# A bias added one stage earlier, and the routing's ten small loads put into one

## The chip, the cores and the metric

The kernel runs on one core of one Trainium2 chip. The metric is the device time of one execution in microseconds (us), median of the runs of one kernel on the same chip. A profile is one such execution; its span, from the first to the last instruction, is slightly shorter than its device time.

## The reference, cut to what matters

Two layers over x of 2 x 1024 tokens and 256 features (D). Each of the four steps adds its result to x and works on a layer norm of x:

```
x = x + gated_slot_attention(layernorm(x))      # 16 heads, 64 slots: "abc" stage
x = x + (fp8(xn, x_scale) @ fp8(W, w_scale).T + bias)   # "fp8" stage, scales from the maxima of |xn| and |W|
x = x + window_attention(layernorm(x))          # 16 heads, window of 64, rotary: "window" stage
xn = layernorm(x)                               # "tail" stage from here
task   = softmax(gelu(mean(xn) @ te_W1.T + te_b1) @ te_W2.T + te_b2)
logits = xn @ Wr.T + 0.5 * (task @ affinity.T)
chosen = top_k(logits + router_bias, 4)         # 4 of 64 experts for each token
x = x + sum(chosen experts, weighted) + 2 shared experts
```

The bias has one value for each of the 256 output features and is the same for all tokens.

## The kernel before

x stays in on-chip memory as X, 16 tiles (NT) of 128 tokens x 256 features. Stages follow each other with a barrier of all engines between them, and within a stage each engine has its own program, in an order written out by hand, with semaphores for what it needs of the others.

**abc stage.** 4 groups of 4 heads, and in each group 16 steps (8 chunks of 128 tokens, the two sequences in turn, slots b = 0 and 1). `step(H, b, ...)` exists once for each engine; TensorE's part is the longest in most steps. In the last group the X tile of a finished chunk is final, so its norm is made at once: VectorE measures it, GpSimd's `rstd_out` (lines 800 and 804) makes the factor, VectorE's `norm_out` (line 629) writes `out_n`, and line 634 takes its maximum. In GpSimd's step, `rstd_out` stands behind the sum `esum` (line 814), `e_low` (line 793) and `chunk` (lines 781, 782), and ahead of `esum_lo` (line 823), which TensorE's prefix sums use (line 354). SyncE loads weights for the next group, then zeroes `xs`, then loads `f_wt` and `f_bias`, the weights and bias of the fp8 stage.

**fp8 stage.** VectorE finds the scales (lines 942 to 952), quantises the weights (lines 966, 958, 961, 963, 971), then groups of 4 tiles: `add_magic` is the three operations of lines 958, 961 and 963. ScalarE scales the input (line 1041), GpSimd makes the quantised `q` (line 929), TensorE transposes it (line 1005) and multiplies (line 1029), and VectorE adds the product to X (line 979, `add_tile`) and measures the tile. At the start of the stage, ahead of its first `q`, GpSimd adds the bias to all 16 tiles of X (line 923); `add_tile` waits for `biased`.

**tail stage.** SyncE issues its loads in order on one queue: seven small ones (Wr, te_W1, te_b1, te_W2, te_b2, affinity, router_bias), the three 512 KB parts `sW` of the shared experts' weights, four tables, the 32 KB `home`, and 8 MB of expert weights `wgu`. TensorE turns 16 tiles of `xn` (line 1867), and between tiles 3 and 4 does the first small matmul of the task gate (line 1884), which waits for six of the small loads by one semaphore, `te_in` at 96. ScalarE copies each turned tile to `xh` (line 2042), VectorE makes the low part `xl` (line 2152). The task gate goes on with a Gelu (line 2049), an Exp (line 2056), and at last `dom_bias` (line 2175), which starts VectorE's chain of the top four (`biased` 2179, `top` 2182, `rest` 2186, `chosen` 2188) and of the places of tokens. When the places of one sequence are there, GpSimd starts to send rows of `xn` to `xs` by 64 indirect transfers (line 1804); on the other engines the shared experts run beside them in 16 units: `up_part` (line 1845), tanh (2073), two products (2258, 2264), `h_hi` and `h_lo` (2077, 2272) and `e_down` (1857). Their weights are split in a high part by ScalarE (line 2064) and a low part by GpSimd (line 1796). At the end 32 groups of expert blocks run (lines 1969, 1981, 2001), and the rows are sent to `ys` and merged.

## Time and profile before

| | |
|---|---|
| device time, three runs | 2049.28, 2048.61, 2039.79 us, median 2048.61 |
| profiled execution, device time | 2047.14 us |
| its span | 2045.3 us |
| busy: TensorE (PE), its weight loads (PEld) | 1780.9 us (87%), 1504.8 us (74%) |
| busy: VectorE (DVE) | 1311.9 us (64%) |
| busy: ScalarE (ACT), GpSimd (POOL) | 803.3 us (39%), 799.7 us (39%) |
| mean granted TensorE clock | 0.924 of full |

The shares are means over all stages. The fp8 stage lies from about 924 us to 965 us of the span, the tail's routing from 1566 us to 1605 us, the sending of rows from 1605 us to 1688 us.

### The profile page before, as it was taken

The page shows a single profiled execution, that of the slowest core. Times are in us where ns is not written, and L with a number is a line of the kernel's source. Part 1 is how long each engine was busy: PE and PEld are TensorE (multiplying, and loading weights), DVE is VectorE, ACT ScalarE, POOL GpSimd, SP SyncE. Part 2 cuts the span into 40 slices and gives each one's busy share as a digit, 9 for nine tenths or more (in the row PEclk, how much of TensorE's full clock was granted, in tenths as well). Part 3 has the DMA queues.
Part 4 walks back from the last instruction along what each step waited for, and adds up shares of the span by engine and source line. Part 5 has one row for each costly group of instructions (what it writes and reads, how often), then busy time and mean ns, then how long its engine had stood idle before and what let it go on. Part 6 is the DMA issues. An engine that isn't in the chain of part 4 may idle for free. (4 is left out here: it accounts for less than half of the span.)

```text
span 2045.3 us, 39346 instructions
## 1 busy us (share of the span) xinstructions
PE 1780.9 (87%) x14392; PEld 1504.8 (74%) x14393; DVE 1311.9 (64%) x2649; ACT 803.3 (39%) x1961; POOL 799.7 (39%) x1082
## 2 busy tenths in 40 slices
PE   5999999999999999983899999999996718688784
PEld 3888888888888888861688888888875516576673
DVE  6777787777777788867766666666764507333334
ACT  3444444444444444422455555555553202122221
POOL 3333433344333543435624334234431670245551
PEclk9999999999999999985999999999997858878886
DMA  2100010002950000001200101000002421644425
GB/s 92 47 0 0 0 48 0 0 0 78 311 11 0 1 1 0 0 1 36 74 2 1 43 2 43 2 1 1 2 2 91 174 106 24 183 130 145 149 100 228
DMA packets 73151, 108.76 MB, mean 53 GB/s; under 512 B 25052, under 2 KB 53916, under 8 KB 72124
## 3 DMA queue, kind: packets, MB, share of 16 engines
q1 hardware_dynamic: 62700, 77.51, 13.3%
q0 software_dynamic: 9168, 25.31, 3.2%
q10 hardware_dynamic: 1152, 4.19, 0.5%
q8 instruction: 82, 1.34, 0.3%
q14 instruction: 49, 0.40, 0.1%
HBM read 62.30 MB, written 44.96 MB: 52 GB/s over the span
## 5 line engine op out<-in xcount | busy, mean ns | idle before, releaser
L1812 POOL DMA_INDIRECT ys<-rows_yb,dest x127 | 121.8, 959 | 201.6 <-ACT rows_yb L2106 170.0
L839 POOL TENSOR_TENSOR a_ms<-a_ms,a_esq 128x4 f32<-128x4 f32 x64 | 14.2, 222 | 446.5 <-DVE a_ms L733 446.5
L1338 ACT ACTIVATE b_prob<-b_sc,b_nmax 128x128 f32<-128x128 f32 x256 | 99.7, 391 | 144.6 <-DVE b_nmax L1429 144.6
L1424 DVE SCALAR_TENSOR_TENSOR b_sc<-b_ps_s,window_mask 128x512 f32<-128x512 f32 x64 | 44.2, 691 | 123.2 <-PE b_ps_s L1217 123.2
L2001 PE MATMUL t_ps<-t_wd,rows_hT 64*128 x256 | 79.5, 461 | 44.2 <-ACT rows_hT L2099 33.7
L1191 PE MATMUL b_ps_u<-xh,b_w_hi 128*128 128x512 f32 x256 | 113.4, 443 | 3.7 <-DVE b_rope L1416 2.7
L602 DVE RECIPROCAL a_rz<-a_ps_sz 128x256 f32<-128x256 f32 x64 | 112.4, 1757 | 3.2 <-PE a_ps_sz L350 3.2
L561 ACT ACTIVATE a_sq<-a_ps_og 128x512 f32<-128x512 f32 x64 | 38.2, 597 | 176.6 <-PE a_ps_og L456 161.2
L1516 POOL TENSOR_TENSOR b_Q<-b_rope 128x512 f32<-128x512 f32 x32 | 41.1, 1285 | 161.7 <-DVE b_rope L1416 161.7
L707 DVE TENSOR_TENSOR a_mix_m<-a_ps_av,square_consts 128x512 f32<-128x512 f32 x64 | 44.3, 692 | 90.4 <-PE a_ps_av L436 90.4
L1191 PE MATMUL b_ps_u<-xl,b_w_hi 128*128 128x512 f32 x256 | 101.5, 396 | 0.0
L1191 PE MATMUL b_ps_u<-xh,b_w_lo 128*128 128x512 f32 x256 | 101.0, 395 | 0.0
L2001 PEld LDWEIGHTS t_ps<-t_wd,rows_hT 64*128 64x128 f32 x256 | 55.0, 226 | 59.2 <-issue 50.2
L1415 DVE TENSOR_TENSOR b_rope<-b_ps_u,rope_cos 128x512 f32<-128x512 f32 x128 | 86.8, 679 | 7.6 <-PE b_ps_u L1191 4.0
L1416 DVE TENSOR_TENSOR b_rope<-b_ps_u,rope_sin 128x512 f32<-128x512 f32 x128 | 87.3, 682 | 0.0
L1981 PEld LDWEIGHTS t_ps<-wgu_all,rows_xT 128*128 128x128 f32 x512 | 72.2, 225 | 14.8 <-issue 14.8
L1981 PE MATMUL t_ps<-wgu_all,rows_xT 128*128 x512 | 78.9, 317 | 2.0 <-DVE rows_xT L2290 2.0
L1256 PE MATMUL b_ps_y<-b_wo_hi,b_oT_hi 128*128 128x256 f32 x256 | 72.9, 285 | 5.6 <-DVE X L1448 4.4
L380 PE MATMUL a_ps_t<-a_wo_hi,a_oT_hi 128*128 128x256 f32 x256 | 73.7, 288 | 1.4 <-DVE a_oT_lo L612 1.4
L495 ACT COPY a_qk<-a_ps_qk 128x512 f32<-128x512 f32 x64 | 37.5, 587 | 92.0 <-PE a_ps_qk L333 92.0
L1804 POOL DMA_INDIRECT xs<-xn_all,place x64 | 63.0, 985 | 26.9 <-issue 19.2
L696 DVE TENSOR_TENSOR a_w<-a_prob,a_rz 128x256 f32<-128x256 f32 x64 | 44.1, 690 | 45.8 <-ACT a_prob L546 45.8
(352 smaller groups left out, 6111.9 us busy)
## 6 DMA issues: line engine op xcount, KB each, us to landing
xs<-a_zeros SPq DMA_DIRECT2D x32, 528.0 KB, 14.6
xn_all<-xs SPq DMA_DIRECT2D x32, 528.0 KB
wgu_all<-wgu SPq DMA_DIRECT2D x4, 2048.0 KB, 14.8
b_w_raw<-Wb SPq DMA_DIRECT2D x12, 512.0 KB, 5.3
wgu_all<-ys ACTq DMA_DIRECT2D x8, 512.0 KB, 12.1
wgu_all<-ys SPq DMA_DIRECT2D x8, 512.0 KB, 12.1
X<-x SPq DMA_DIRECT2D x2, 1024.0 KB, 7.0
a_w_raw<-Wv SPq DMA_DIRECT2D x4, 512.0 KB, 6.2
```

The lines of the kernel that those rows point to most:

```text
L380: last = nc.tensor.matmul(ps_t[:, 0:D], x[:, b, h, :], w[:, h, :], start=(h == 0 and i == 0), stop=(h == GH - 1 and i == 2))
L602: nc.vector.reciprocal(rz[:, b, :], ps_sz[:, GQ:2 * GQ]).then_inc(c["rz_out"], 1)
L707: nc.vector.tensor_tensor(pairs(mix_m[:, b, :, :]), ps_as, tri.unsqueeze(1).unsqueeze(1).broadcast_to([P, 2, 2, P]), ALU.mult).then_inc(c[ ...
L1191: last = nc.tensor.matmul(ps_u[:, c, :], w[:, k, cols], x[:, k, tokens(U)], start=(k == 0 and i == 0), stop=(k == KD - 1 and i == 2))
L1256: last = nc.tensor.matmul(ps_y[:, 0:D], x[:, h, :], w[:, g % 2, h, :], start=(h == 0 and i == 0), stop=(h == GH - 1 and i == 2))
L1338: last = nc.scalar.activation(prob[:, n % 2, h, :], sc[:, h % 2, h // 2, :], ACT.Exp, bias=nmax[:, at:at + 1], accum_out=den[:, n % 2, 0, ...
L1415: nc.vector.tensor_tensor(rope[:, U % 2, c, 0, :], ps_u[:, c, :], cos[:, at], ALU.mult)
L1416: nc.vector.tensor_tensor(rope[:, U % 2, c, 1, :], ps_u[:, c, :], sin[:, at], ALU.mult)\
L1804: pool.indirect_dma_start(xs, bass.IndirectOffsetOnAxis(ap=place[:, t, k:k + 1], axis=0), xn[:, t, :], None).then_inc(sent, 16)
L1812: pool.indirect_dma_start(ys, bass.IndirectOffsetOnAxis(ap=dest[:, i % HOMES, j:j + 1], axis=0), yb[:, i % YR, j // 2, j % 2, :], None).th ...
L1981: last = nc.tensor.matmul(ps_h[:, i % 2, j, :], xT[:, i % 2, j // 2, c:c + P], wgu[:, k * P:E_ * D][:, ds(e[j], P)], start=(k == 0), stop= ...
L2001: last = nc.tensor.matmul(ps_y[:, j // 2, j % 2, :], hT[:, i % 2, j, :], wd[:, ds(e[j], D)], start=True, stop=True)
```

## The change

Three edits. First, the bias is added within the abc stage: a helper `bias_out` on GpSimd adds it to a tile of X one step after the tile's norm was made, and the loop over 16 tiles at the start of the fp8 stage goes, with `add_tile`'s wait for it. Two of the 16 additions stand at the very end of GpSimd's abc program. `f_wt` and `f_bias` are loaded ahead of the zeroing of `xs`. Second, the ten small operands of the routing (the seven above and three tables) are packed by the host's layout code into one array `route`, 128 rows of 666 values, and come in one load with one semaphore; `own`, `home` and `wgu` follow the shared weights sooner. Third, ScalarE's three high copies of the shared experts' weights are taken from behind the last logits copy and spread between the copies of turned tiles.

```diff
@@ abc stage, SyncE
+            sp.dma_start(f_wt[:], A["f_w"].rearrange("(k p) d -> p k d", p=P)).then_inc(f_in, 16)
+            sp.dma_start(f_bias[:], A["f_bias"].unsqueeze(0).broadcast_to([P, D])).then_inc(f_in, 16)
             sp.wait_ge(cleared, 1)
...
-            sp.dma_start(f_wt[:], A["f_w"].rearrange("(k p) d -> p k d", p=P)).then_inc(f_in, 16)
-            sp.dma_start(f_bias[:], A["f_bias"].unsqueeze(0).broadcast_to([P, D])).then_inc(f_in, 16)
             sp.wait_ge(f_in, 32)
@@ abc stage, GpSimd
+            def bias_out(G, tile):
+
+                pool.wait_ge(c["out_norm"], done(G - LAST))
+                nc.gpsimd.tensor_tensor(X[:, tile, :], X[:, tile, :], f_bias[:], ALU.add)
...
                 if tile_two is not None:
                     rstd_out(H - 2, tile_two)
+                if tile_three is not None:
+                    bias_out(H - 3, tile_three)
                 pool.wait_ge(c["esum_hi"], done(H))
...
             rstd_out(NG * STEPS - 2, CH - 1)
+            bias_out(NG * STEPS - 3, 2 * CH - 2)
             rstd_out(NG * STEPS - 1, 2 * CH - 1)
+            bias_out(NG * STEPS - 2, CH - 1)
+            bias_out(NG * STEPS - 1, 2 * CH - 1)
@@ fp8 stage
             nc.gpsimd.tensor_copy(ident_b[:], ident).then_inc(const, 1)
-            with pool.Fori(0, NT) as t:
-                xt = X[:, ds(t, 1), :].rearrange("p a d -> p (a d)")
-                nc.gpsimd.tensor_tensor(xt, xt, bias[:], ALU.add).then_inc(biased, 1)
...
                 dve.wait_ge(product, t + 1)
-                dve.wait_ge(biased, t + 1)
@@ tail stage, SyncE
-            sp.dma_start(wr[:], A["Wr"].rearrange("(k p) e -> p k e", p=P)).then_inc(wr_in, 16)
-            sp.dma_start(w1[:], A["te_W1"].rearrange("(k p) e -> p k e", p=P)).then_inc(te_in, 16)
...
-            sp.dma_start(rbias[:], A["router_bias"].unsqueeze(0).broadcast_to([P, E_])).then_inc(te_in, 16)
+            sp.dma_start(small_raw[:], A["route"]).then_inc(small_in, 16)
             for j in range(3):
                 sp.dma_start(raw[:, j, :], A["sW"][j, :, :]).then_inc(raw_in, 16)
-            for table, n in ((cum, "cum"), (steps, "steps"), (number, "number"), (own, "own")):
-                sp.dma_start(table[:], A[n]).then_inc(tables_in, 16)
+            sp.dma_start(own[:], A["own"]).then_inc(tables_in, 16)
@@ tail stage, TensorE, ScalarE and VectorE
-            pe.wait_ge(te_in, 96)
+            pe.wait_ge(small_in, 16)
...
+            def shared_high(j):
+                act.wait_ge(raw_in, 48)
+                nc.scalar.copy(s_hi[:, j, :], raw[:, j, :]).then_inc(shared_hi, 1)
...
             for t in range(8, 12):
                 x_copy_high(t)
+            shared_high(0)
             act.wait_ge(exp_t, 1)
             nc.scalar.activation(task[:, 2, :], task[:, 1, :], ACT.Exp).then_inc(exp_t, 1)
             logits_copy(1)
             for t in range(12, 16):
                 x_copy_high(t)
+            shared_high(1)
             logits_copy(2)
+            shared_high(2)
             logits_copy(3)
-            act.wait_ge(raw_in, 48)
-            for j in range(3):
-                nc.scalar.copy(s_hi[:, j, :], raw[:, j, :]).then_inc(shared_hi, 1)
```

How this moves instructions is shown at three places. GpSimd before, from the end of the abc stage (the last two `rstd_out`) to the first `q` of the fp8 stage, where line 923 is the loop's one addition, run 16 times:

```order
L800 TENSOR_SCALAR out_rstd<-out_meanvar 128x1
L804 TENSOR_TENSOR out_rstd<-out_rstd,a_minus_half 128x1
L800 TENSOR_SCALAR out_rstd<-out_meanvar 128x1
L804 TENSOR_TENSOR out_rstd<-out_rstd,a_minus_half 128x1
L219 UNCONDITIONAL_BRANCH
L51 ISA
L918 UNCONDITIONAL_BRANCH
L920 CAST q_ident_b<-square_consts 128x128
L921 UNCONDITIONAL_BRANCH
L921 ISA
L923 TENSOR_TENSOR X<-X,out_bias 128x256
```

The same place in the changed program:

```order
L800 TENSOR_SCALAR out_rstd<-out_meanvar 128x1
L804 TENSOR_TENSOR out_rstd<-out_rstd,a_minus_half 128x1
L810 TENSOR_TENSOR X<-X,out_bias 128x256
L800 TENSOR_SCALAR out_rstd<-out_meanvar 128x1
L804 TENSOR_TENSOR out_rstd<-out_rstd,a_minus_half 128x1
L810 TENSOR_TENSOR X<-X,out_bias 128x256 x2
L219 UNCONDITIONAL_BRANCH
L51 ISA
L930 UNCONDITIONAL_BRANCH
L932 CAST q_ident_b<-square_consts 128x128
L938 TENSOR_TENSOR q_q<-q_t,q_magic 128x1024 x4
```

Three additions now stand ahead of the stage's end, two of them behind the last factor, and the first `q` is the second thing that GpSimd does in the fp8 stage. The other 13 additions stand in the steps of the last group, behind the factor of a tile and ahead of `esum_lo`.

ScalarE before, in the tail, from the Exp of the task gate to the first tanh of the shared experts (`xh` are the copies of turned tiles, `t_lT` those of logits):

```order
L2056 ACT_TABLE_LOAD
L2056 ACTIVATE t_task<-t_task 2x4
L2038 COPY t_lT<-t_ps 128x512
L2042 CAST xh<-t_ps 128x2x128 x4
L2038 COPY t_lT<-t_ps 128x512 x2
L2064 CAST s_hi<-s_raw 128x1024 x3
L2073 ACTIVATE s_raw<-t_ps 128x512
```

And in the changed program:

```order
L2050 CAST s_hi<-s_raw 128x1024
L2069 ACT_TABLE_LOAD
L2069 ACTIVATE t_task<-t_task 2x4
L2046 COPY t_lT<-t_ps 128x512
L2054 CAST xh<-t_ps 128x2x128 x4
L2050 CAST s_hi<-s_raw 128x1024
L2046 COPY t_lT<-t_ps 128x512
L2050 CAST s_hi<-s_raw 128x1024
L2046 COPY t_lT<-t_ps 128x512
L2084 ACTIVATE s_raw<-t_ps 128x512
```

The first copy of shared weights stands ahead of the table load and the Exp; the other two stand ahead of the third and the fourth logits copy.

SyncE's queue in the changed tail (of before, the seven small loads stood in the place of the first row, and three tables ahead of `own_slot`):

```order
L1742 DMA r_small<-route 128x666
L1744 DMA s_raw<-sW 128x1024 x3
L1745 DMA own_slot<-own 128x128
L1746 DMA xn_all<-home 128x16x4
L1749 DMA wgu_all<-wgu 128x4096 x4
```

Nine issues fewer stand ahead of `wgu`, and six fewer ahead of the shared weights.

## Rows read from the trace of the kernel before

**Rows 1.** The page's first line.

```profile
span 2045.3 us, 39346 instructions
```

**Rows 2.** Timeline, end of the abc stage and first half of the fp8 stage: start us, us, engine, line, operation.

```profile
922.67 0.41 DVE L629 TENSOR_SCALAR out_n<-X,out_meanvar,out_rstd 128x256 f32<-128x256 f32 x1 [0.37 <-POOL out_rstd L804]
923.12 0.42 DVE L634 TENSOR_REDUCE out_amax<-out_n 128x1 f32<-128x256 f32 x1
...
925.28 16.15 POOL L923 TENSOR_TENSOR X<-X,out_bias 128x256 f32 x16
...
928.09 0.91 DVE L966 TENSOR_SCALAR q_t<-out_wt,q_inv 128x512 f32<-128x512 f32 x1
...
933.03 1.10 DVE L958 TENSOR_SCALAR q_magic<-q_t 128x1024 int32<-128x1024 int32 x1
...
935.29 1.63 DVE L963 TENSOR_TENSOR q_t<-q_t,q_magic 128x1024 f32<-128x1024 f32 x1
...
941.39 4.65 POOL L929 TENSOR_TENSOR q_q<-q_t,q_magic 128x1024 bf16<-128x1024 f32 x2
943.78 0.34 PEld L1005 LDWEIGHTS q_psT<-q_ident_b,q_q 128*128 128x128 bf16 x4 [10.32 <-POOL q_q L929]
```

**Rows 3.** Timeline, third group of the fp8 stage, with GpSimd idle beside VectorE.

```profile
948.76 0.68 DVE L958 TENSOR_SCALAR q_magic<-q_t 128x1024 int32<-128x1024 int32 x1
...
949.48 0.69 DVE L961 TENSOR_SCALAR q_magic<-q_magic 128x1024 f32<-128x1024 f32 x1
...
950.20 1.23 DVE L963 TENSOR_TENSOR q_t<-q_t,q_magic 128x1024 f32<-128x1024 f32 x1
...
951.51 2.35 POOL L929 TENSOR_TENSOR q_q<-q_t,q_magic 128x1024 bf16<-128x1024 f32 x1 [5.47 <-DVE q_t L963]
```

**Rows 4.** Timeline, one step of the abc stage's last group.

```profile
794.66 0.74 POOL L823 TENSOR_TENSOR a_esum_lo<-a_esum,a_esum_hi 128x256 fp32r<-128x256 f32 x1
...
798.45 0.28 PE L354 MATMUL a_ps_sz<-a_esum_lo,a_sums_r 128*128 128x256 f32 x1
...
803.22 0.20 POOL L839 TENSOR_TENSOR a_ms<-a_ms,a_esq 128x4 f32<-128x4 f32 x1 [7.19 <-DVE a_ms L733]
```

**Rows 5.** Timeline, start of the tail stage.

```profile
1566.42 0.37 SPq L1727 DMA_DIRECT2D r_wr<-Wr  x1
...
1569.00 0.36 SPq L1733 DMA_DIRECT2D r_rbias<-router_bias  x1
...
1570.47 0.37 ACT L2042 CAST xh<-t_ps 128x256 fp32r<-128x256 f32 x1 [0.39 <-PE t_ps L1867]
...
1573.38 0.98 PE L1884 MATMUL t_ps<-t_xmean,r_w 128*128 128x2 f32 x4 [2.95 <-DMA r_rbias<-router_bias]
```

**Rows 6.** DMA issues of two 256 KB loads: count, KB each, median us to landing.

```profile
a_w_raw<-Wq SPq DMA_DIRECT2D x4, 256.0 KB, 2.8
...
a_w_raw<-Ws SPq DMA_DIRECT2D x4, 256.0 KB, 5.0
```

**Rows 7.** Timeline, the Exp of the task gate and the shared weights' copies.

```profile
1581.96 1.28 ACT L2056 ACT_TABLE_LOAD   x1
...
1584.13 0.16 PE L1897 MATMUL t_ps<-square_consts,t_task 2*4 2x2 f32 x1 [0.51 <-DVE t_task L2167]
...
1589.28 2.94 ACT L2064 CAST s_hi<-s_raw 128x1024 fp32r<-128x1024 f32 x3
```

**Rows 8.** Timeline, a link of the top-four chain on VectorE.

```profile
1596.74 1.78 DVE L2188 TENSOR_TENSOR t_chosen<-t_rest,t_biased 128x1024 bf16<-128x1024 f32 x1
```

**Rows 9.** Windows while rows are sent: PE, PEld, DVE, ACT, POOL busy, clock, DMA.

```profile
1645.00:1665.00 20.00, 0.58 (x1) 0.00 (x0) 1.23 (x2) 0.60 (x1) 15.12 (x17) 0.50 0.28 104
1665.00:1696.00 31.00, 9.30 (x23) 6.10 (x24) 1.97 (x3) 1.06 (x2) 17.15 (x18) 0.50 0.23 82
```

**Rows 10.** Timeline, TensorE while rows are sent, and in the expert groups.

```profile
1685.01 0.59 PE L1845 MATMUL t_ps<-xh,s_lo 128*128 128x512 f32 x1 [2.21 <-issue]
...
1792.05 3.75 PE L2001 MATMUL t_ps<-t_wd,rows_hT 64*128 x8 [5.25 <-issue]
```

More of the change, by code:

```diff
@@ L888, in fp8_stage @@
         sem = semaphores(nc, ctx, "q")
-        xn, _, _, amaxes, wt, bias = out_norm
+        xn, _, _, amaxes, wt, _ = out_norm
         amax = sb("amax", [P, 2])
@@ L909, in fp8_stage @@
         psA = ctx.enter_context(nc.psum_tensor("q_psA", [P, 512], F32))
-        const, biased, chain, maxed, p_max, peaked, p_all, scaled, added_magic, scaled_x = (
-            sem(n) for n in ("const", "biased", "chain", "maxed", "p_max", "peaked", "p_all", "scaled", "added_magic",
+        const, chain, maxed, p_max, peaked, p_all, scaled, added_magic, scaled_x = (
+            sem(n) for n in ("const", "chain", "maxed", "p_max", "peaked", "p_all", "scaled", "added_magic",
                              "scaled_x"))
@@ L1614 @@
 HOMES = 2 * YR
+RW1 = KD * E_
+RBIAS = RW1 + KD * HT
+RAFF, RCUM = RBIAS + E_, RBIAS + 2 * E_
+RSTEPS = RCUM + 2 * E_
+RW2, RB2 = RSTEPS + B * T // BLK, RSTEPS + B * T // BLK + ND
+RB1, RNUMBER = RB2 + ND, RB2 + ND + 1
+RSMALL = RNUMBER + 1
 def tail_stage(nc, X, ident, tri, ones, wgu, xn, acc, small, planes, shared_w, rows, spots, before, A, xs, ys, out):
@@ L1623, in tail_stage @@
         sem = semaphores(nc, ctx, "t")
-        wr, w1, b1, w2, b2, aff, rbias, cum, steps, number = small
+        small_raw, wr, w1, b1, w2, b2, aff, rbias, cum, steps, number = small
         xh, xl = planes
@@ L1694, in tail_stage @@
             sem(n) for n in ("logits_read", "place_out", "ids_out", "sent", "held"))
[L1696 to L1697 removed]
+        small_in, tables_in, raw_in, p_mean, mean_out = (
+            sem(n) for n in ("small_in", "tables_in", "raw_in", "p_mean", "mean_out"))
         turned, x_hi, x_lo = sem("turned"), sem("x_hi"), sem("x_lo")
@@ L2431, in program @@
         raw = bt("s_raw", [P, 3, GP * D])
-        wr, w1, b1 = bt("r_wr", [P, KD, E_]), bt("r_w1", [P, KD, HT]), bt("r_b1", [HT, 1])
-        w2, b2, aff = bt("r_w2", [HT, ND]), bt("r_b2", [B, ND]), bt("r_aff", [ND, E_])
-        rbias, cum = bt("r_rbias", [P, E_]), bt("r_cum", [E_, 2 * E_])
-        steps, number = bt("r_steps", [E_, B * T // BLK]), bt("r_number", [P, 1])
-        small = (wr, w1, b1, w2, b2, aff, rbias, cum, steps, number)
+        small_raw = bt("r_small", [P, RSMALL])
+        wr = small_raw[:, 0:KD * E_].rearrange("p (k e) -> p k e", k=KD)
+        w1 = small_raw[:, RW1:RW1 + KD * HT].rearrange("p (k h) -> p k h", k=KD)
+        rbias, aff = small_raw[:, RBIAS:RBIAS + E_], small_raw[0:ND, RAFF:RAFF + E_]
+        cum, steps = small_raw[0:E_, RCUM:RCUM + 2 * E_], small_raw[0:E_, RSTEPS:RSTEPS + B * T // BLK]
+        w2, b2 = small_raw[:, RW2:RW2 + ND], small_raw[0:B, RB2:RB2 + ND]
+        b1, number = small_raw[:, RB1:RB1 + 1], small_raw[:, RNUMBER:RNUMBER + 1]
+        small = (small_raw, wr, w1, b1, w2, b2, aff, rbias, cum, steps, number)
         tail_stage(nc, X, ident, tri, ones, wgu, xn, acc, small, (xh, xl), (s_hi, s_lo, raw), rows,
@@ L2506, in arrays @@
     a["wd"] = np.ascontiguousarray(g("Wd").transpose(1, 0, 2).reshape(F_, E_ * D))
-    return a | constants()
+    c = constants()
+    small = np.zeros((P, RSMALL), np.float32)
+    small[:, 0:RW1] = a["Wr"].reshape(KD, P, E_).transpose(1, 0, 2).reshape(P, KD * E_)
+    small[:, RW1:RBIAS] = a["te_W1"].reshape(KD, P, HT).transpose(1, 0, 2).reshape(P, KD * HT)
+    small[:, RBIAS:RAFF] = a["router_bias"][None, :]
+    small[0:ND, RAFF:RCUM] = a["affinity"]
+    small[0:E_, RCUM:RSTEPS] = c["cum"]
+    small[0:E_, RSTEPS:RW2] = c["steps"]
+    small[:, RW2:RB2] = a["te_W2"]
+    small[0:B, RB2:RB1] = a["te_b2"][None, :]
+    small[:, RB1], small[:, RNUMBER] = a["te_b1"], c["number"][:, 0]
+    for n in ("Wr", "te_W1", "te_W2", "affinity", "te_b1", "te_b2", "router_bias"):
+        del a[n]
+    for n in ("cum", "steps", "number"):
+        del c[n]
+    a["route"] = small
+    return a | c
 def kernel(**inputs):
```

28 lines of the change are left out of this document (12 added, 16 removed).

## The prediction

> **What bounds the kernel now.** I read the page first for the length of the span, 2045.3 us [rows 1], then the timeline of the three places that the change touches, then the windows of the stretch behind them. The shares of the table say little here, since each stage has its own limit; what counts is which wait ends last in the stretch that is edited.
>
> In the fp8 stage TensorE stands idle for 10.3 us until GpSimd's first `q`. The reader should see that this `q` is late twice over [rows 2]. Its input is there at 935.29 + 1.63 = 936.92, but GpSimd starts it at 941.39, when the 16 bias additions are through, which run for 16.15 us from 925.28. And VectorE, which makes the input, is itself slow beside those additions: its three operations on 1024 columns take 1.10, 1.10 (933.03 and the next, which fills the time to 935.29) and 1.63 us, and in a later group, with GpSimd idle, 0.68, 0.69 and 1.23 us [rows 3]. So the additions set the start of the products directly and through VectorE.
>
> In the abc stage's last group GpSimd is no limit: behind its last small operation of a step it waits 7.19 us for VectorE [rows 4]. In the tail the first four tiles are turned by 1570.5, and TensorE then waits 2.95 us for the last of the seven small loads, issued at 1569.00 and there at 1573.3 [rows 5].
>
> **The fp8 stage.** Take the additions away and two terms fall. VectorE from 928.09 to 936.92 is 8.8 us of nearly unbroken work. The ratio of the 1024-column operations without and with GpSimd is (0.68 + 0.69 + 1.23) / (1.10 + 1.10 + 1.63) = 2.60 / 3.83 = 0.68 [rows 2, 3], so the 8.8 us become 6.0, a gain of 2.8; I take 3.0, as the short operations ahead of it overlap too. The bounds are 0 (no speed-up at all) and 3.5. The first `q` may then start at 936.9 - 3.0 = 933.9 instead of 941.4.
>
> Two things are given back. First, the `q` itself, 2.35 us alone [rows 3], now runs beside VectorE's next `add_magic`. No row shows this pair. The nearest is the additions: 16.15 / 16 = 1.01 us each beside a busy VectorE, while one 256-column operation of GpSimd takes 0.74 us in the abc stage [rows 2, 4], a factor 1.36. So `q` takes 2.35 to 3.2 us; I take 3.0, near the upper end, as VectorE has no gap there, and it costs 0.65. Second, the abc stage ends later. Its last norm ends at 922.67 + 0.41 = 923.08, the maximum behind it at 923.54 [rows 2]. The last two bias additions follow `rstd_out`; the last needs that norm, and the one ahead of it runs from 922.65 to about 923.4, so the last one ends at 923.4 + 0.74 = 924.1 to 924.7 and holds the barrier by 0.6 to 1.2 us; I take 0.8.
>
> The first `q` is thus done at 933.9 + 0.8 + 3.0 = 937.7, where TensorE's transposes started at 943.78 [rows 2]. Behind them VectorE must be through with its second `add_magic`: 934.7 + 3.8 (the contended sum above) = 938.5, less than 1 us behind the first transposes, whose product needs a copy and a matmul first, so it is no new wait. The second `q` starts at 938.5 and ends at 940.9. Before, VectorE had added the first four tiles and began its third group at 948.76 [rows 3], 5.0 us behind the first transposes; now that is 942.7, and the second `q` is there. It fits, with 1.8 us to spare. From there the stage is paced by VectorE (adds, measures, `add_magic`) as before, so the gain stays: 943.8 - 937.7 = **6.0 us**. Bounds: without any speed-up and with the dearest `q` and barrier, 4.5 - 0.85 - 1.2 = 2.4; with the best of all, 4.5 + 3.5 - 0.6 = 7.4.
>
> The Trainium skill has a rule that speaks against the edit, GPSIMD Engine Reference, Specifications: GpSimd shares its SBUF interfaces with VectorE and collides with instructions that use a two-port mode or two SBUF inputs. By that rule the additions carry their collisions with them into the abc stage, and the first `q` slows `add_magic`. The trace agrees that two engines slow each other, and the working above holds without the rule.
>
> **The abc stage's steps.** 13 additions of 0.74 to 1.0 us go ahead of `esum_lo`, which starts at 794.66 and ends at 795.40, while TensorE's product that reads it starts at 798.45 [rows 4]. The cover is 3.0 us, so 1.0 is hidden; without it each step would pay it, 13 us in all. Queued behind the addition stand `esum_lo` and two tiny operations, and then GpSimd idles 7.19 us. `bias_out` waits for a norm that was made a step earlier, so that wait is over. VectorE's own operations may lose some 0.3 us a step, and its program has gaps while TensorE works on. I cost the steps at 0, with an upper bound of 13 x 0.3 = 4 us if VectorE's gaps were none. Loading the weights and the bias ahead of the zeroing of `xs` moves two issues on SyncE's queue some 300 us before anyone reads what they bring: nothing.
>
> **The tail.** The one load is 128 x 666 x 4 bytes = 333 KB, issued at 1566.42. A 256 KB load takes 2.8 us first in its queue and 5.0 us third [rows 6]; scaled by size, 3.6 us, so it lands at 1570.0, between 1569.2 and 1571.4. TensorE is free for the small matmul at 1570.5 [rows 5], ScalarE's copy of the same tile being at 1570.47. The gain is 1573.4 - 1570.5 = 2.9 us, with 1.9 as lower bound. GpSimd's split of Wr gets its load later than before, when it was the first of the queue, but TensorE turns four more tiles ahead of the first logits that want it.
>
> The moved copies take 2.94 / 3 = 0.98 us each [rows 7]. The first stands ahead of the table load and the Exp. TensorE already waits 0.51 us for what follows that Exp at 1584.13 [rows 7], with nothing beside it as cover, so all of the 0.98 us is on the path, and the turning of the last four tiles is queued behind it. The other two have a cover: they delay the third and the fourth logits copy by less than a copy each, since ScalarE waits for TensorE there, and what reads those copies stands in TensorE's queue behind the matmul of `dom_bias`, which starts the chain. Uncovered they would cost up to 1 us. The shared weights are issued 2.6 us sooner (behind 1566.42 instead of behind 1569.00 [rows 5]), so I expect no wait for them. GpSimd's three low parts move ahead of the top-four chain. They overlapped `chosen`, which took 1.78 us [rows 8], where a VectorE operation on as many columns takes 1.23 us with GpSimd idle [rows 3]: 0.5 us off the chain. Sum: 2.9 - 1.0 + 0.5 = **2.4 us**, from 0 (1.9 - 1.0 - 1.0) to 3.0.
>
> **What follows.** From there to the end everything hangs on that chain: the places release the sending of rows, and the windows show TensorE busy only 0.58 of 20 us and 9.3 of 31 us until the sending is over near 1696 [rows 9], with 2.21 us of issue ahead of a matmul of 0.59 us [rows 10]. So the engines lack instructions, not data, and the stretch is tied to the sending. If it starts 2.4 us sooner, it ends 2.4 us sooner.
>
> The sum is 6.0 + 2.4 = 8.4 us, about 8.5. The profiled execution has 2047.14 us around its span of 2045.3, and becomes 2038.6; the median of the three runs is 2048.6, 1.5 above it, so I forecast **2040.0 us**. A measurement of this kernel tells a change from none at about 0.5%, some 10 us: the runs of before differ by 9.5 us.
>
> **The rivals.** *The collisions stay* (by the rule named above): the three operations are no faster, since `q` and the moved additions slow VectorE instead, and up to 4 us go into the steps. For it speaks that no row shows a `q` beside `add_magic`; against it, that the 16 additions are gone from the stretch where VectorE was slow. Gain 2.4 to 4.5 in the fp8 stage, 1 to 2 in the tail: 2048.6 - 4.5 = 2044 us. Chance 0.18.
>
> *Instructions come at other places.* VectorE's program loses 15 waits ahead of the sending, so whatever piece of its program is late in that stretch ends elsewhere. VectorE, ScalarE and TensorE are each late in turn there. If VectorE is late one unit further on, TensorE loses the 9.3 us of work it did from 1665 to 1696 [rows 9] to the time behind; if its lateness among the expert groups no longer falls together with TensorE's, one more wait of 5.25 us comes [rows 10]. It decides the sign at 8.5 us: the first alone gives 2049.4, both give 2054.7, slower than before. Against it: TensorE's own program has the same instructions in the same number. Chance 0.06. The same mechanism the other way (TensorE gets further before it runs dry), or a TensorE clock that rises earlier because its idle 10 and 3 us are cut, gives 4 to 8 us more: 2034. Chance 0.12.
>
> The Trainium skill, Runtime: NRT & Kernel Launch, Instruction fetch mechanics, says that programs are streamed in blocks of 256 instructions. By it a shift of 15 is a small part of a block; no row here shows the blocks.
>
> *Nothing is gained in the fp8 stage*, since VectorE paces it all the same, would need VectorE busy until 943.8; but with at most 3.8 us for its second `add_magic` it is through by 936.9 + 3.8 = 940.7. I count it with the first rival.
>
> **The numbers.** My own case has chance 0.64 and by its bounds 2036 to 2044. The range 2031 to 2047 leaves out half of the slow case, the best of the fast one and unlucky medians. Faster by over 0.5% needs under 2038.4: two fifths of my case and most of the fast one, 0.37. Slower by over 0.5% is the dear end of the slow case, 0.05. Within 0.5%: 0.58.
>
> **What would show it.** GpSimd's first `q` starting near 934.7 and the first transposes near 937.7; the three `add_magic` operations of the first group at 0.7, 0.7 and 1.2 us; the stage ending 6 us sooner; the steps of the last group as long as before. In the tail, line 1884's matmul some 4 us behind the first issue instead of 7; TensorE waiting 1.5 us for the Exp; `chosen` near 1.25 us; the sending 8.5 us sooner in the span, and as far from the end as before. The prediction is wrong if the steps lengthen, if the second `q` is late, or if the time from the first sent row to the end changes by more than 3 us.

## The result, and the profile after

| | before | after |
|---|---|---|
| device time, median of 20 runs each (us) | 2047.47 (2035.25 to 2058.57) | 2038.07 (2026.72 to 2043.76) |
| ratio after / before, 95% interval | | 0.9959, 0.9943 to 0.9974 |
| profiled execution, device time | 2047.14 us | 2029.74 us |

The change gains 0.41%, some 8.4 us of 2047. The forecast was 2040.0 us in a range of 2031 to 2047. Single runs of either kernel differ among themselves by 17 to 23 us, twice the gain. So the size of the gain is taken from the ratio, and its place from the stretches that take the same time in every profile. After's profile happens to be one of the shortest executions of its kernel, and its 17 us less span must not be read as gain.

The page's first line for the kernel after, which answers to [rows 1]:

```profile
span 2028.0 us, 39275 instructions
```

The timeline of the kernel after at the end of the abc stage and in the fp8 stage, columns as in [rows 2]:

```profile
921.37 0.72 POOL L810 TENSOR_TENSOR X<-X,out_bias 128x256 f32<-128x256 f32 x1
921.44 0.80 DVE L629 TENSOR_SCALAR out_n<-X,out_meanvar,out_rstd 128x256 f32<-128x256 f32 x1 [0.37 <-POOL out_rstd L804]
922.32 0.72 POOL L810 TENSOR_TENSOR X<-X,out_bias 128x256 f32<-128x256 f32 x1 [0.23 <-DVE out_n L629]
924.30 0.69 DVE L951 TENSOR_REDUCE out_amax<-out_wt 128x1 f32<-128x512 f32 x1 [1.60 <-PEq L52]
...
930.10 0.69 DVE L967 TENSOR_SCALAR q_magic<-q_t 128x1024 int32<-128x1024 int32 x1
930.83 0.69 DVE L970 TENSOR_SCALAR q_magic<-q_magic 128x1024 f32<-128x1024 f32 x1
931.56 1.23 DVE L972 TENSOR_TENSOR q_t<-q_t,q_magic 128x1024 f32<-128x1024 f32 x1
932.87 2.72 POOL L938 TENSOR_TENSOR q_q<-q_t,q_magic 128x1024 bf16<-128x1024 f32 x1 [8.30 <-DVE q_t L972]
933.42 2.71 DVE L970 TENSOR_SCALAR q_magic<-q_magic 128x1024 f32<-128x1024 f32 x1
...
935.64 0.61 PE L1013 MATMUL q_psT<-q_ident_b,q_q 128*128 128x128 bf16 x4 [4.84 <-POOL q_q L938]
...
936.16 1.22 DVE L972 TENSOR_TENSOR q_t<-q_t,q_magic 128x1024 f32<-128x1024 f32 x1
937.47 2.35 POOL L938 TENSOR_TENSOR q_q<-q_t,q_magic 128x1024 bf16<-128x1024 f32 x1 [1.89 <-DVE q_t L972]
```

`add_magic`'s three operations take 0.69, 0.69 and 1.23 us where [rows 2] had 1.10, 1.10 and 1.63, and the first transposes start at 935.64 instead of 943.78. The stage's first operation on VectorE starts at 924.30 (924.76 before) and the window stage's first at 956.86 (965.00). So the stage takes 32.56 us instead of 40.24. The price at the end of the abc stage can be seen too. The last norm takes 0.80 us beside a bias addition, before 0.41. And the last addition, through at 923.04, holds the barrier: VectorE's wait there is 1.60 us.

One step of the abc stage's last group, as in [rows 4]:

```profile
794.09 0.75 POOL L810 TENSOR_TENSOR X<-X,out_bias 128x256 f32<-128x256 f32 x1
794.79 0.73 POOL L830 TENSOR_TENSOR a_esum_lo<-a_esum,a_esum_hi 128x256 fp32r<-128x256 f32 x1
...
802.64 0.20 POOL L846 TENSOR_TENSOR a_ms<-a_ms,a_esq 128x4 f32<-128x4 f32 x1 [6.49 <-DVE a_ms L733]
```

GpSimd's idle time fell from 7.19 to 6.49 us, the 0.7 us of the addition. The steps go on at 13.5 us.

The timeline of the tail after, as in [rows 5, 7, 8]:

```profile
1558.49 0.34 SPq L1742 DMA_DIRECT2D r_small<-route  x1
...
1562.30 0.85 PE L1892 MATMUL t_ps<-t_xmean,r_small 128*128 128x2 f32 x4
...
1570.63 1.05 ACT L2050 CAST s_hi<-s_raw 128x1024 fp32r<-128x1024 f32 x1
1571.70 1.28 ACT L2069 ACT_TABLE_LOAD   x1
1574.17 0.16 PE L1905 MATMUL t_ps<-square_consts,t_task 2*4 2x2 f32 x1 [1.81 <-DVE t_task L2178]
1574.27 2.30 PE L1875 MATMUL t_ps<-square_consts,xn_all 128*128 128x128 f32 x8
...
1580.50 0.29 DVE L2186 SCALAR_TENSOR_TENSOR t_dom_bias<-t_ps,r_small 128x128 f32<-128x128 f32 x1 [3.06 <-PE t_ps L1913]
1587.96 1.22 DVE L2199 TENSOR_TENSOR t_chosen<-t_rest,t_biased 128x1024 bf16<-128x1024 f32 x1
1589.33 1.01 PE L1927 MATMUL t_ps<-t_chosen,t_tri_b 128*128 128x512 bf16 x2 [4.15 <-DVE t_chosen L2199]
1591.13 2.10 PE L1935 MATMUL t_ps<-t_quads,t_ones_b 128*128 128x448 bf16 x6
1593.17 1.03 PE L1939 MATMUL t_ps<-t_base,t_ones_b 64*128 64x512 bf16 x2
1593.81 0.69 DVE L2217 TENSOR_TENSOR t_slot<-t_ps,t_chosen 128x512 f32<-128x512 f32 x1 [1.16 <-PE t_ps L1939]
```

The small matmul comes 3.81 us behind the first load instead of 6.96, and yet the first row is sent 38.53 us behind it, before 38.67. The 3.15 us are gone again on the way. Windows of the same profile around these rows show where to look (the stretch and its length, then busy us and instructions of PE, PEld, DVE, ACT and POOL, then TensorE's granted clock, then the DMA share and GB/s):

```profile
1574.00:1578.00 4.00, 3.76 (x15) 2.80 (x16) 2.23 (x6) 2.44 (x5) 0.10 (x1) 0.57 0.97 414
1584.00:1588.00 4.00, 1.19 (x6) 0.65 (x4) 3.85 (x38) 0.46 (x1) 0.00 (x0) 0.99 0.61 256
1588.00:1592.00 4.00, 2.18 (x9) 0.86 (x10) 3.45 (x8) 0.00 (x0) 0.00 (x0) 0.50 0.02 4
```

The granted clock is 0.57 in the 4 us in which the last four tiles are turned, and 0.50, the lower of TensorE's two levels (1.2 GHz), when the rank matmuls of lines 1935 and 1939 run (they count, from the chosen experts, the place of each token's row). Ahead of the turned tiles TensorE had waited 1.81 us, ahead of the rank matmuls 4.15 us. In the kernel before, whose lines 1919, 1927 and 1931 these are, it had waited 1.65 us, and they took about half as long:

```profile
1598.88 0.38 PE L1919 MATMUL t_ps<-t_chosen,t_tri_b 128*128 128x512 bf16 x1 [1.65 <-DVE t_chosen L2188]
...
1600.38 1.15 PE L1927 MATMUL t_ps<-t_quads,t_ones_b 128*128 128x448 bf16 x6
1601.46 0.60 PE L1931 MATMUL t_ps<-t_base,t_ones_b 64*128 64x512 bf16 x2
```

While rows are sent, in the stretches that answer to [rows 9], TensorE is busy 3.33 of 20 and 6.39 of 31 us, where before it was 0.58 and 9.30. As in [rows 10] it has waits with nothing to wait for:

```profile
1637.00:1657.00 20.00, 3.33 (x5) 1.24 (x5) 0.69 (x1) 0.60 (x1) 15.18 (x16) 0.50 0.30 108
1657.00:1688.00 31.00, 6.39 (x18) 4.76 (x19) 4.11 (x20) 1.22 (x2) 17.72 (x18) 0.50 0.23 83
```

```profile
1683.70 0.59 PE L1853 MATMUL t_ps<-xl,s_hi 128*128 128x512 f32 x1 [2.21 <-issue]
```

### The profile page after: what moved, and what is told of

Same layout as the page of the kernel before. It is cut to its first block and busy times, and to the rows that moved or that the text cites. A ratio compares the mean times of both kernels' runs of the same rounds, so it can differ in the third digit from the quotient of the medians.

```text
span 2028.0 us, 39275 instructions
## 1 busy us (share of the span) xinstructions
PE 1785.8 (88%) x14393; PEld 1508.3 (74%) x14393; DVE 1312.5 (65%) x2649; ACT 804.2 (40%) x1961; POOL 797.0 (39%) x1082
## 3 DMA queue, kind: packets, MB, share of 16 engines
q1 hardware_dynamic: 61552, 77.59, 13.5%
## 5 line engine op out<-in xcount | busy, mean ns | idle before, releaser
L2322 DVE SCALAR_TENSOR_TENSOR rows_hg<-rows_th,t_ps 128x256 f32<-128x256 f32 x32 | 13.5, 422 | 97.6 <-ACT rows_th L2103 56.6
```

## The experiments

Places in one profile of each kernel (us). "fp8" is VectorE's first operation of the fp8 stage to its first of the window stage, "q" the same start to GpSimd's first `q`. The tail's places count from SyncE's first load of that stage: the small matmul on the mean, the transpose of the task gate, `t_dom_bias`, `t_chosen` (its length in brackets), the first `t_slot`, the first row sent. The last column is from that row to the span's end.

| kernel | q | fp8 | mean | task | dom_bias | chosen | slot | sent | to the end |
|---|---|---|---|---|---|---|---|---|---|
| before | 16.63 | 40.24 | 6.96 | 17.71 | 22.96 | 30.32 (1.78) | 35.47 | 38.67 | 440.2 |
| after | 8.57 | 32.56 | 3.81 | 15.68 | 22.01 | 29.47 (1.22) | 35.32 | 38.53 | 431.0 |
| e1 bias alone | 8.56 | 32.56 | 6.75 | 17.50 | 22.76 | 30.23 (1.68) | 35.28 | 38.49 | 441.0 |
| e2 tail alone | 16.63 | 40.23 | 3.81 | 15.68 | 21.95 | 29.31 (1.23) | 35.16 | 38.37 | 438.1 |
| e3 copies back | 8.57 | 32.56 | 3.81 | 14.42 | 19.69 | 27.17 (1.66) | 32.19 | 35.40 | 433.0 |
| e4 half the additions | 10.63 | 34.62 | 7.89 | 18.46 | 23.73 | 31.08 (1.79) | 37.50 | 40.70 | 442.9 |
| e5 behind the Exp | 8.56 | 32.56 | 3.82 | 14.43 | 19.76 | 27.23 (1.23) | 33.09 | 36.29 | 435.6 |
| e6 TensorE kept busy | 8.56 | 32.55 | 3.81 | 14.42 | 19.75 | 27.22 (1.22) | 31.82 | 35.02 | 440.1 |
| e7 waits back | 8.56 | 32.56 | 3.81 | 15.68 | 22.03 | 29.39 (1.22) | 35.24 | 38.45 | 443.2 |
| e8 no additions | 8.57 | 32.57 | 3.81 | 15.68 | 22.02 | 29.50 (1.22) | 35.35 | 38.55 | 440.6 |
| e9 copies alone | 16.63 | 40.23 | 7.25 | 19.26 | 25.54 | 32.89 (1.23) | 38.75 | 41.95 | 424.4 |
| e10 `q` in four | 8.57 | 34.42 | 3.81 | 15.68 | 21.96 | 29.43 (1.22) | 35.28 | 38.48 | 433.2 |

The last column runs over 19 us. Before and e9, whose programs differ in the place of three ScalarE copies alone, and these lie ahead of that stretch, show 440.2 and 424.4. So a few us there say nothing about a kernel. The sending itself is not what varies: from the first to the last of the 64 transfers it is 80.4 to 82.0 us in all twelve. From there to the first input of an expert group (ScalarE's first `rows_xT`) it is 65.8 to 76.0 us, and from that to the last such input 221.5 to 237.0.

The columns ahead of `sent` repeat better, but not for the kernels with the seven small loads. Before, e1 and e4 have the same program in the tail and send the first row at 38.67, 38.49 and 40.70 us. The kernels with the whole change in the tail (after, e2, e7, e8, e10) lie between 38.37 and 38.55.

e4, e5, e8, e9 and e10 were run once. The kernel before was run again beside each group of experiments, and the ratios are to those runs: its median was 2046.01 us beside e1 to e4, 2048.30 us beside e5 to e8, and one run gave 2041.14 us beside e9 and e10. So medians of different groups are not compared here.

### e1: the bias edit alone; e2: the tail's edits alone

The kernel before with one part each:

```diff
@@ e1: before, and the abc and fp8 parts of the change
+            def bias_out(G, tile):
...
-            with pool.Fori(0, NT) as t:
@@ e2: before, and the tail parts of the change
+            sp.dma_start(small_raw[:], A["route"]).then_inc(small_in, 16)
...
+            shared_high(0)
             act.wait_ge(exp_t, 1)
```

> The bias part alone; the tail is as before. If the fp8 stage is where the change's gain lies: from VectorE's first operation of the fp8 stage to its first of the window stage 32.6 us instead of 40.2, the tail from its first load to the first sent row 38.7 us as before, and a ratio to before of 0.996 (8 us). Rival, that much of the 9 us comes from the tail or from the stretch behind the first sent row: ratio 0.998 or more here.

> The tail part alone (one load, copies spread); the bias as before. If the load's 3.1 us are all given back ahead of the sending: 38.5 us from the first load to the first sent row, and a ratio of 1.000 within 0.0015. Rival, the tail gives 2.4 us as forecast and the profile of the change was an odd one: 36.3 us and a ratio of 0.999.

Measured: e1 2036.9 us median of 12, ratio to before 0.9964 (0.9944 to 0.9984), some 7.4 us; e2 2042.95 us median of 12, ratio 0.9988 (0.9965 to 1.0011), which is no difference that can be told. The stages in the table say the same: the bias edit takes 7.7 us out of the fp8 stage, the tail's edits together 0.3 us out of the 38.67 up to the first row sent. (Against e4's 40.70, the same tail as before in another execution, it would be 2.3; e4 below shows why.)

### e3: the shared copies back behind the last logits copy

```diff
@@ after, ScalarE in the tail
-            shared_high(0)
             act.wait_ge(exp_t, 1)
...
-            shared_high(1)
             logits_copy(2)
-            shared_high(2)
             logits_copy(3)
+            for j in range(3):
+                shared_high(j)
```

> The change with ScalarE's three high copies back behind the last logits copy. Theory 1, the copies took the load's gain, by the first one ahead of the Exp (1.1 us) and by letting TensorE finish its first shared matmuls early, idle longer and work at the low clock in the rank matmuls (1.2 us): the first sent row comes 35.5 to 36.2 us behind the first load instead of 38.5, TensorE waits about 0.5 us at the task transpose, and chosen takes 1.8 us again. Theory 2, the earlier 8 MB load slows what stands beside it: 38 us still. Ratio to before 0.9945 by theory 1, 0.996 by theory 2.

Measured: 2034.63 us median of 12, ratio to before 0.9958 (0.9935 to 0.9981). This interval holds the ratios of both theories, so the time does not choose between them; the places do. The first row goes at 35.40 us, 3.1 sooner than in the kernel after, though `chosen` is nearly as slow as before (1.66 us). The task gate comes 1.26 us sooner, and from there to `t_dom_bias` it takes 5.27 us instead of 6.33. The rows of e3 that answer to the tail's rows above:

```profile
1575.39 0.16 PE L1905 MATMUL t_ps<-square_consts,t_task 2*4 2x2 f32 x1 [0.68 <-DVE t_task L2177]
1575.49 0.88 PE L1875 MATMUL t_ps<-square_consts,xn_all 128*128 128x128 f32 x6
...
1591.66 1.15 PE L1935 MATMUL t_ps<-t_quads,t_ones_b 128*128 128x448 bf16 x6
1592.74 0.60 PE L1939 MATMUL t_ps<-t_base,t_ones_b 64*128 64x512 bf16 x2
```

Six transposes take 0.88 us here, eight took 2.30 us in the kernel after, and the rank matmuls take half as long. So the load's 3.15 us are real, and the copies took them back.

### e4: half of the additions left in the fp8 stage

The kernel before with a loop over 8 tiles instead of 16; the bias of the other eight tiles is left out.

```diff
-            with pool.Fori(0, NT) as t:
+            with pool.Fori(0, NT // 2) as t:
...
-                dve.wait_ge(biased, t + 1)
+                dve.wait_ge(biased, min(t + 1, NT // 2))
```

> The kernel before with 8 of the 16 bias additions (the bias is left out of the other 8 tiles), to part the two terms of the fp8 stage. The additions end near 925.3 + 8.5 = 933.8, ahead of the first q's input, so the direct wait is gone and the collisions stay until then. If VectorE is slowed only while additions run: its operations up to 933 take what they took before (0.83 to 1.1 us), those behind 0.7 and 1.2 us, and the first q starts near 935.7, 5.7 us sooner than before and 2.8 later than in the change. If the collisions cost VectorE nothing: the first q starts at 936.9. If all gain came from them: no sooner than 940.

Measured: the eight additions are over 6.04 us after their start, sooner than the 8.5 expected, and `q` starts at 10.63 us instead of 16.63 (16 additions) or 8.57 (none). Here `q` waits 4.07 us for VectorE, so no addition holds it directly. The 2.06 us to the kernel after are slower VectorE operations alone, beside eight additions. Of the whole 8.06 us the direct wait is the 4.47 of [rows 2] (936.92 to 941.39), and 3.6 are VectorE's speed.

The same profile shows something about the tail, which this edit leaves as before. The small matmul comes at 7.89 us, as the last small load lands later. And TensorE's clock falls at another place. In both profiles TensorE waits some 1.65 us for GpSimd's first low part and then does the shared product. In that of before it does so at a granted clock of 0.57 at first, and the product takes 4.3 us; in e4 at 1.00, and it takes 3.0. Windows of 4 us at that place, before, then e4:

```profile
1592.00:1596.00 4.00, 3.09 (x8) 2.50 (x9) 3.85 (x36) 0.22 (x1) 4.00 (x3) 0.57 0.98 418
```

```profile
1585.00:1589.00 4.00, 2.35 (x14) 1.98 (x14) 3.85 (x30) 1.65 (x2) 4.00 (x2) 1.00 1.00 430
```

So in e4 TensorE stands for 2.77 us instead of 1.65 ahead of the rank matmuls, and these get the low clock:

```profile
1593.11 1.01 PE L1919 MATMUL t_ps<-t_chosen,t_tri_b 128*128 128x512 bf16 x2 [2.77 <-DVE t_chosen L2188]
...
1594.91 2.10 PE L1927 MATMUL t_ps<-t_quads,t_ones_b 128*128 128x448 bf16 x6
```

From `chosen` to the first `t_slot` it takes 6.42 us instead of 5.15, 1.3 of the 2.0 us by which e4 sends its first row later than before. So the program of before can have the slow rank matmuls too.

### e5 and e6: what keeps TensorE's clock up in the tail

Ahead of `chosen` TensorE has two shared products of six matmuls each, `up_part(0, 0)` and `up_part(1, 0)`. e6 issues the second one three times.

```diff
@@ e5: after, ScalarE
-            shared_high(0)
             act.wait_ge(exp_t, 1)
             nc.scalar.activation(task[:, 2, :], task[:, 1, :], ACT.Exp).then_inc(exp_t, 1)
             logits_copy(1)
+            shared_high(0)
@@ e6: e5, and on TensorE the second shared product three times over
-            up_part(1, 0)
+            up_part(1, 0, repeats=3)
```

> The changed kernel with one move in the tail: the first of the shared weights' three copies stands behind logits_copy(1), so behind the table load and the Exp of the task gate, instead of ahead of them. Theory (two things took back the tail's gain: 1.1 us of copy ahead of the Exp, and the low granted clock of TensorE in its short products once it had run dry): the transpose of the task gate comes 14.4 to 14.7 us behind the first load instead of 15.7, dom_bias near 20.5, `chosen` 1.22 us; TensorE still has nothing to do for some 4 us ahead of `chosen`, so its rank matmuls (lines 1935 and 1939) still take 2.1 and 1.0 us at a granted clock of 0.5, and the first row is sent 36.5 to 37.5 us behind the first load (changed kernel 38.53, copies put back 35.40). Rival (the clock costs nothing, all of it is the copy ahead of the Exp and the slower link beside GpSimd): rank matmuls near 1.15 and 0.60 us and the first row sent at 35.0 or sooner. Rival two (the place of the copy does not matter): 38.5.

> As e5, with the shared weights' first product up_part(1, 0) issued three times over into the same bank, the last one being the one that counts, so that TensorE is at work until shortly before `chosen`; what is computed is unchanged. Clock theory: the granted clock is 1.0 at the rank matmuls, which take 1.15 and 0.60 us instead of 2.10 and 1.03, VectorE waits less for them, and the first row is sent 34.5 to 35.5 us behind the first load, some 1.3 us sooner than in e5 and some 3 sooner than in the changed kernel. Rival (the slow rank matmuls have another cause, such as late instructions or the banks): they stay at 2.1 and 1.0 and the first row goes at the time of e5 or, with 6 to 8 us more work queued ahead of them, later. Against the kernel before the ratio by the clock theory is 0.9945 (the fp8 stage's 8 us and 3.3 of the tail, of 2047); by the rival 0.995 to 0.996.

Measured: e5 sends the first row at 36.29 us (one execution of 2035.24 us), e6 at 35.02, with 2036.14 us median of 9 runs, ratio to before 0.9941 (0.9919 to 0.9963). In e5 the copy ahead of the Exp is gone, the wait for the task gate is 0.58 us, and the last tiles are turned at a clock of 1.00; `t_dom_bias` comes 2.25 us sooner. The rank matmuls of lines 1935 and 1939 stay slow, as expected, though one ahead of them (line 1927) still takes 0.38 us; the row is sent 0.2 us ahead of the stretch expected. Timeline of e5, then of e6, then e6's windows up to and at the rank matmuls:

```profile
1590.30 0.38 PE L1927 MATMUL t_ps<-t_chosen,t_tri_b 128*128 128x512 bf16 x1 [4.37 <-DVE t_chosen L2199]
...
1591.89 2.10 PE L1935 MATMUL t_ps<-t_quads,t_ones_b 128*128 128x448 bf16 x6
1593.92 1.03 PE L1939 MATMUL t_ps<-t_base,t_ones_b 64*128 64x512 bf16 x2
```

```profile
1588.00 0.38 PE L1927 MATMUL t_ps<-t_chosen,t_tri_b 128*128 128x512 bf16 x1 [1.65 <-DVE t_chosen L2199]
...
1589.50 1.15 PE L1935 MATMUL t_ps<-t_quads,t_ones_b 128*128 128x448 bf16 x6
1590.58 0.60 PE L1939 MATMUL t_ps<-t_base,t_ones_b 64*128 64x512 bf16 x2
```

```profile
1584.00:1588.00 4.00, 2.35 (x11) 1.74 (x11) 3.86 (x27) 0.00 (x0) 0.00 (x0) 1.00 0.78 336
1588.00:1592.00 4.00, 2.31 (x14) 0.89 (x13) 3.61 (x10) 0.00 (x0) 0.00 (x0) 0.99 0.01 4
```

e6 has 12 matmuls more than e5 ahead of `chosen` and is 1.27 us sooner behind it. Nothing else differs, so the slow rank matmuls are the low clock behind the idle time, of 4.37 us in e5 and 1.65 us in e6. This is shown. The low clock at the turned tiles goes away together with the copy and the longer wait; that the wait alone makes it was not separated.

### e7: VectorE's waits put back

```diff
@@ after, VectorE, add_tile
                 dve.wait_ge(product, t + 1)
+                dve.wait_ge(scaled, 1)
```

> The changed kernel with one wait more on VectorE in each tile of the fp8 stage, on a count that has long been reached, so 16 instructions that cost next to nothing and put VectorE's program behind them where it stood in the kernel before (to one instruction). Theory (the place of VectorE's instructions does not matter for the stretch in which the engines starve for instructions): fp8 stage 32.6 to 33.2 us, ratio against the kernel before 0.9955 to 0.997, first sent row to end inside the 431 to 443 us that single executions have shown so far. Rival (the changed kernel's stretch behind the first sent row was 431 us in its profile because VectorE's program is 15 instructions shorter there): 440 us from the first sent row to the end, and a median that gives back some 5 to 8 us, ratio 0.998 to 1.000.

Measured: 2037.7 us median of 8, ratio to before 0.9954 (0.9925 to 0.9982); fp8 stage 32.56 us; the stretch behind the first sent row 443.2 us. The times side with the theory: the place of VectorE's instructions moves nothing that can be told, though the interval just reaches the rival's 0.998. The 443.2 us behind the first sent row could be taken for the rival, but kernels without this edit show such values too (the last column above).

### e8: the additions left out

The kernel after without the 16 additions; the bias is missing from the result.

```diff
-                nc.gpsimd.tensor_tensor(X[:, tile, :], X[:, tile, :], f_bias[:], ALU.add)
```

> The changed kernel with the 16 bias additions left out altogether, so the tiles reach the fp8 stage without the bias. It prices what the additions cost where they stand now. Theory: nothing in the steps of the abc stage (13.5 us each, as before and after), and some 0.8 us at its end (the last norm 0.41 instead of 0.80 us, the barrier 1.2 instead of 1.6 us behind the last maximum), so the fp8 stage starts 0.4 to 1.2 us sooner than in the changed kernel relative to the last step; the fp8 stage itself stays at 32.56 us. Rival (the additions collide with VectorE in every step): 13 steps by up to 0.3 us, so the abc stage ends up to 4 us sooner.

Measured: from VectorE's last `X<-a_ps_t,X` to the first operation of the fp8 stage 4.28 us (919.47 to 923.75), in the kernel after 5.09 (919.21 to 924.30): the additions cost 0.81 us there. In the steps they cost nothing: the same operation comes at 786.35, 799.86 and 813.35 in the kernel after and at 786.32, 799.81 and 813.30 here. Windows of 30 us from 780 on, after, then e8, show why; VectorE is busy 0.8 us longer, and TensorE as good as always in both:

```profile
780.00:810.00 30.00, 29.70 (x256) 25.71 (x256) 25.50 (x49) 12.87 (x30) 14.80 (x29) 1.00 0.00 0
```

```profile
780.00:810.00 30.00, 29.75 (x256) 25.76 (x256) 24.70 (x49) 12.85 (x30) 12.80 (x26) 1.00 0.00 0
```

### e9: the copies moved, all else as before

```diff
@@ before, ScalarE: the three shared_high of the change, the loads and the bias as they were
+            shared_high(0)
             act.wait_ge(exp_t, 1)
```

> The kernel before with the shared weights' three copies alone moved to where the changed kernel has them (the first ahead of the task gate's Exp, the others between the logits copies, GpSimd's low parts following them); the loads and the bias stay as before, so the task gate's matmul still waits for the seventh small load. Theory (the moved copies cost the tail what the single load gains): the transpose of the task gate comes 18.5 to 19.5 us behind the first load instead of 17.71, TensorE runs dry ahead of `chosen` and its rank matmuls take 2.1 and 1.0 us at a granted clock of 0.5, `chosen` takes 1.22 us, and the first row is sent 40.5 to 42 us behind the first load (kernel before 38.67). Rival (the copies are hidden and only speed up `chosen`): 38.1 to 38.7.

Measured: the first row at 41.95 us, 3.28 later than before: 1.55 by the task gate (0.29 of it already ahead of the mean), 1.03 from there to `t_dom_bias`, nothing from there to `chosen`, 0.71 from there to `t_slot`, nothing behind. `chosen` itself takes 1.23 us, as forecast. Without the 0.29, which the loads and not the copies make, it is 3.0 us. So the copies by themselves cost what the load gains, measured against the profile of before; against e4, whose rank matmuls are slow already, it would be 1.9 us from the mean to the first row sent (34.70 instead of 32.81).

### e10: the first `q` in four pieces

```diff
-                nc.gpsimd.tensor_tensor(q[:, g % 2, :], t_[:, g % 2, :], magic[:, g % 2, :], ALU.subtract)\
-                    .then_inc(quant, 1)
+                for lo in range(0, QW, QW // 4 if g == 0 else QW):
+                    hi = lo + (QW // 4 if g == 0 else QW)
+                    last = nc.gpsimd.tensor_tensor(q[:, g % 2, lo:hi], t_[:, g % 2, lo:hi], magic[:, g % 2, lo:hi],
+                                                   ALU.subtract)
+                last.then_inc(quant, 1)
```

> The changed kernel with GpSimd's first `q` of the fp8 stage (1024 columns, 2.72 us) written as four operations of 256 columns. Theory (a VectorE operation that cannot run beside a GpSimd operation waits until that operation ends, whatever is left of it): VectorE's second operation on the next group (line 970), 2.71 us beside the undivided `q`, now waits for at most one of four, 0.7 to 1.5 us. Rival (it waits until GpSimd is idle): 2.5 to 3.2 us again. The four together take 2.7 to 3.2 us either way. For the stage: if VectorE's stall of 2 us is off the path, as the equal pace behind it says, the stage stays at 32.3 to 32.9 us; if it is on the path, it falls to 30.5 to 31.5.

Measured, in VectorE's timeline and GpSimd's groups by shape (busy us and mean ns behind the bar):

```profile
935.86 1.10 DVE L973 TENSOR_SCALAR q_magic<-q_magic 128x1024 f32<-128x1024 f32 x1
936.99 1.63 DVE L975 TENSOR_TENSOR q_t<-q_t,q_magic 128x1024 f32<-128x1024 f32 x1
```

```profile
L940 POOL TENSOR_TENSOR q_q<-q_t,q_magic 128x256 bf16<-128x256 f32 x4 | 4.6, 1170 | 8.3 <-DVE q_t L975 8.3
```

VectorE's operation waits for one piece, 1.10 us instead of 2.71, as the theory said. But the pieces together take 4.6 us, not 2.7 to 3.2, since VectorE now gets in between them, and the stage takes 34.42 us, 1.86 longer: this part of the expectation missed on both of its sides. It shows that VectorE's 2 us of stall were off the path and GpSimd's `q` on it. The undivided `q` is fast because it keeps VectorE out.

## Why the prediction was right, and where it was not

**The sum.** 8.5 us were forecast, and the ratio gives 8.4 (5.3 to 11.7). The parts were off in opposite directions. The fp8 stage, forecast at 6.0, gave 7.68 - 0.81 = 6.9 us net of the later abc end. The tail, forecast at 2.4, gave 0.14, in e2 0.3. That is 7.0 together; the 1.4 us between that and the ratio lie within its interval, and no run assigns them to a place. The tail can hold some of them, as the kernel before sends its first row up to 2 us later in another execution (e4). So that 8.4 came so close to 8.5 is luck: by the stages one term was 0.9 too small and the other 2.3 too large. In the two profiles the first row is sent 8.07 us sooner in the span (1597.02 instead of 1605.09), but 1.24 of them lie ahead of the last `X<-a_ps_t,X` of the abc stage, which starts anywhere from 917.29 to 922.38 in the twelve profiles, with the bias edit and without.

**The fp8 stage.** The direct wait was 4.5, as read. VectorE's speed gave 3.6 where 3.0 was taken, above the stated bound of 3.5 (e4 parts the two). The short operations on 512 columns fell to 0.43 us (e4 has them at 0.83 beside the additions), more than the ratio of the long ones. The `q` took 2.72 instead of 3.0 us. Its partner paid: VectorE's line 970 stood still until the `q` was through. I had spread the slowdown over both engines and let the `q` and VectorE's three operations overlap as in [rows 2]; VectorE's second `add_magic` ended at 937.38, 4.6 us behind the first and not 3.8, which still did no harm. The Trainium skill, SBUF — State Buffer, section "SBUF: two separate sides", describes an exclusive lock on a port pair between GpSimd and a VectorE instruction in a two-port mode or with two SBUF inputs, held by whichever starts first for its whole instruction. No row shows the mode of line 970, but the times agree: line 967, begun 0.17 us ahead of the `q`, took its usual 0.69 us while the `q` took 2.72 instead of 2.35; line 970, begun behind it, took 2.71; and in e10 the piece is the unit of waiting.

**The abc stage.** The end was forecast 0.8 us later, 0.81 measured (e8). The steps were forecast at 0: GpSimd's idle time took the addition, and VectorE's gaps took 0.8 us in 30 (e8).

**The tail.** This is the step that failed, "2.9 - 1.0 + 0.5". Against the profile of before, the load gave 3.15 instead of 2.9, the copy ahead of the Exp cost 1.12 instead of 1.0, `chosen` gave 0.56 instead of 0.5. What was missing is the price of two things that I had called hidden, and the sum had no term for TensorE's clock. From the task gate to `t_dom_bias` it takes 6.33 us instead of 5.25, since TensorE turns the last tiles at a granted clock of 0.57. And between `chosen` and `t_slot` 1.26 us go to rank matmuls at the lower level: the shared product, which kept TensorE at work until 1.65 us ahead of the reader of `chosen`, was done early, and TensorE stood for 4.15 us. With 0.10 from `t_dom_bias` to `chosen`, which is no cost of the copies (that link takes 7.47 us in e1 without them and 7.36 in e2 with them), 3.15 - 1.12 - 1.08 - 0.10 - 0.70 = 0.15. The 0.70 is 1.26 less the 0.56 of `chosen`. e9 finds the same items with the loads of before, apart from the 0.10; e5 removes the first price and e6 both. The 0.70 is a price of the copies only where the kernel before keeps its clock, as in its own profile and e1, and not in e4.

**The rivals.** *The collisions stay* is wrong for the stage as a whole, right for one operation that the path does not need. *Instructions come at other places* found no support in e7. Its fast side would have been read out of after's profile (431.0 us against 440.2), and so would the prediction's own alarm, a change of more than 3 us behind the first sent row. That alarm was badly set: the stretch differs by up to 19 us between single executions. What decides its length in one execution stays open.

**A version better than both** is e6, by the stages: 3.5 us ahead of the kernel after in the tail, all else equal. The simpler e3, which just leaves the copies where they were, has 3.1 of these. By the times neither is told apart from the kernel after: the ratios to before are 0.9941 (0.9919 to 0.9963) for e6, 0.9958 (0.9935 to 0.9981) for e3 and 0.9959 (0.9943 to 0.9974) for the kernel after.

## What to carry to other kernels

Work taken off one engine beside another pays twice where they slow each other, and the working must count both: here 4.5 us of queueing and 3.6 of speed. Filler work that keeps TensorE busy up to the next link of a chain has a value that no wait shows; before bringing it forward, look at what the short matmuls behind the new gap cost at the lower clock. And a copy ahead of an Exp that TensorE already waits for is on the path in full: place such work behind it.
